# Own rows loaded into the gather buffer, and a gather that adds to them, in rounds 4 to 6 of a graph network

## The diff under test

In rounds 4 to 6 the sync queue loads the own rows of a tile into the gather buffer (even pairs use `g_src`, odd pairs `g_dst`, so that there are four buffers for the two tiles of two pairs), and the gather, released by that load, adds the source rows to what the buffer holds. TensorE transposes the buffer once; the transposes of the own rows and the add on VectorE go, and the matmul reads the scan's output. For the sum over a run to hold the own row once, the tables are scaled to zero at slots that end no run (`c3` and `dv2e`, set up once).

```diff
-            selfs = {3: (0, 1, 2), 4: (3,), 5: (4,), 6: (5,), 7: (6, 3)}
+            selfs = {3: (0, 1, 2), 7: (6, 3)}
...
+                    if r in (4, 5, 6):
+                        if not (isinstance(k, int) and k < 2):
+                            wait(sp, "e_T", 2 * r * PAIRS + g - 4, sep=True)
+                        transfer(sp, sum_all[part.odd][b], edge_rows(table[r - 1], g), got_fill[part.odd][b])
...
+            def gather(dst, src, index, sm, op=ALU.bypass):
                 for j in range(J):
                     pool.indirect_dma_start(
                         out=dst[:, j, :], out_offset=None, in_=src,
-                        in_offset=bass.IndirectOffsetOnAxis(ap=index[:, j:j + 1], axis=0)
+                        in_offset=bass.IndirectOffsetOnAxis(ap=index[:, j:j + 1], axis=0), compute_op=op
                     ).then_inc(sm, 16)
...
+                    elif r in (4, 5, 6):
+
+                        pool.wait_ge(got_fill[q][b], LOAD * Parts(r, k).fills)
+                        gather(sum_all[q][b], table[r - 1], column(index, g), got_sum[q][b], ALU.add)
...
-                        wait_dma(pe, got_self[b], 3 * PAIRS + (r - 4) * PAIRS + k + 1, LOAD)
-                        to_cols(r_bank(r, b), lambda j: self_in[0][b][:, j, :]).then_inc(s["e_self_T"], 1)
+                        buf = (g_src, g_dst)[part.odd]
+                        wait_dma(pe, got_sum[part.odd][b], part.fills, 16 * J)
...
-                        wait(pe, "self_add", 2 * (K - 4 * PAIRS) + b)
-                        by_rows(e_bank(r, b), run_self[b], w_gcn[r - 4][:, :]).then_inc(s["e_rows"], 1)
+                        wait(pe, "scan", G)
+                        by_rows(e_bank(r, b), run[b], w_gcn[r - 4][:, :]).then_inc(s["e_rows"], 1)
...
-                    by_col(e_out[b], e2[b], "dv2", g, ACT.Relu if r < 6 else ACT.Copy
+                    by_col(e_out[b], e2[b], "dv2e" if r < 6 else "dv2", g, ACT.Relu if r < 6 else ACT.Copy
...
+            st.inc(v.tensor_tensor(col["dv2e"][:, :], col["dv2"][:, :], col["ends"][:, :], ALU.mult))
...
-                    if r in (4, 5, 6):
-                        q = 2 * (K - 4 * PAIRS) + b
-                        wait(dve, "scan", G)
-                        wait(dve, "e_self_T", q)
-                        v.tensor_tensor(run_self[b][:, :], ps[r_bank(r, b)][:, 0:C], run[b][:, :], ALU.add
-                                        ).then_inc(s["self_add"], 1)
```

More of the change, by code:

```diff
@@ L112, in gnn_kernel @@
         src_i, dst_i, slot_or_zero, slot_or_local, out_row = (t[0:P, :] for t in index_of.values())
-        names = ("srcp1 j1 tile1 cnt sq1 dv1 rcnt deg dv2 cnt16 c3 c7 d7 e7 f7 dstf tmpa tmpb own").split()
+        names = ("srcp1 j1 tile1 cnt sq1 dv1 rcnt deg dv2 cnt16 c3 c7 d7 e7 f7 dstf tmpa tmpb own ends dv2e").split()
         col = {n: sb(f"col_{n}", [P, T]) for n in names}
@@ L173, in gnn_kernel @@
         xdT = pair_of("xdT", [128, C])
-        run_self = xdT
         self_in = [g_dst, loc[1], loc[2]]
@@ L219, in gnn_kernel @@
             "u_step z_step z_step2 u_step2 u_var u_std u_scl x_out_rdy loc1_ps loc1_sb loc2_ps loc2_sb v_rdy "
-            "e_T e_self_T e_dT_sb scan self_add e_rows e_mean e_ps_free e_var e_std e_rdy e_scaled e_biased e_shift e_w e_vv "
+            "e_T e_dT_sb scan e_rows e_mean e_ps_free e_var e_std e_rdy e_scaled e_biased e_shift e_w e_vv "
             "step0 step3 step7 step8 "
@@ L229, in gnn_kernel @@
         got_prep = pair_sem("got_prep")
+        got_fill = [pair_sem(f"got_fill{q}") for q in range(2)]
+        got_sum = [pair_sem(f"got_sum{q}") for q in range(2)]
+        sum_all = [g_src_all, g_dst_all]
         got_w = pair_sem("got_w")
@@ L290, in gnn_kernel, with __init__ @@
         class Parts:
-            def __init__(self, r, k, like=None):
+            def __init__(self, r, k, like=None, step=0):
                 self.r, self.k, self.like = r, k, like
+                self.odd = (k if like is None else like) % 2
+                done = ((PAIRS + 1) // 2, PAIRS // 2)[self.odd]
+                self.fills = step + ((k if like is None else like) // 2 + 1 + (r - 4) * done)
                 at = CHAIN.get(r)
@@ L348, in rounds @@
                         k = step * by + (peeled + i)
-                        body(r, k, Parts(r, k, peeled + i))
+                        body(r, k, Parts(r, k, peeled + i, step))
                 if finish:
@@ L443, in loads @@
                             wait(sp, "e_w", 2 * g - 3, sep=True)
-                        elif r != 4 or not isinstance(k, int) or k:
-                            wait(sp, "e_self_T", 2 * (r - 4) * PAIRS + g - 2, sep=True)
                         for i, t in enumerate(selfs[r]):
@@ L494, in _ @@
                         k = step * by + (peeled + i)
-                        loads(r, k + 1, Parts(r, k + 1, peeled + i + 1))
+                        loads(r, k + 1, Parts(r, k + 1, peeled + i + 1, step))
                         stores(r, k, Parts(r, k, peeled + i))
@@ L548, in _ @@
             pool.wait_ge(s["setup_in"], n_setup_in[0])
-            def gather(dst, src, index, sm):
+            def gather(dst, src, index, sm, op=ALU.bypass):
                 for j in range(J):
@@ L694, in edge_in @@
                         wait(pe, "scan", G - before)
-                    wait_dma(pe, got_src[b], K + 1, 16 * J)
-                    to_cols(e_bank(r, b), lambda j: g_src[b][:, j, :]).then_inc(s["e_T"], 1)
+                    buf = g_src
                     if r in (4, 5, 6):
-                        wait_dma(pe, got_self[b], 3 * PAIRS + (r - 4) * PAIRS + k + 1, LOAD)
-                        to_cols(r_bank(r, b), lambda j: self_in[0][b][:, j, :]).then_inc(s["e_self_T"], 1)
+                        buf = (g_src, g_dst)[part.odd]
+                        wait_dma(pe, got_sum[part.odd][b], part.fills, 16 * J)
+                    else:
+                        wait_dma(pe, got_src[b], (K if r < 4 else K - 3 * PAIRS) + 1, 16 * J)
+                    to_cols(e_bank(r, b), lambda j: buf[b][:, j, :]).then_inc(s["e_T"], 1)
                 def edge_out(b):
@@ L874, in gathered @@
                     wait(pe, "xg_sb", 2 * k + b - 1)
-                    wait_dma(pe, got_src[b], 8 * PAIRS + k + 1, 16 * J)
+                    wait_dma(pe, got_src[b], 5 * PAIRS + k + 1, 16 * J)
                     to_cols("e", lambda j: g_src[b][:, j, :]).then_inc(s["xg_T"], 1)
@@ L1082, in edge_1 @@
                     if r == 7:
-                        wait_dma(act, got_self[b], 6 * PAIRS + 2 * (k + 1), LOAD)
+                        wait_dma(act, got_self[b], 3 * PAIRS + 2 * (k + 1), LOAD)
                         if not isinstance(k, int):
@@ L1225, in _ @@
             st.inc(v.tensor_tensor(col["tmpa"][:, :], dst_i[:, :], next_i[:, :], ALU.not_equal))
+            st.inc(v.tensor_tensor(col["ends"][:, :], dst_i[:, :], next_i[:, :], ALU.not_equal))
             st.inc(v.tensor_scalar(centre_i[:, :], centre_i[:, :], NB - 1, None, ALU.bitwise_and))
@@ L1373, in _ @@
             st.wait()
-            st.inc(v.tensor_scalar(col["c3"][:, :], col["c3"][:, :], 0.25, None, ALU.mult))
+            st.inc(v.tensor_tensor(col["dv2e"][:, :], col["dv2"][:, :], col["ends"][:, :], ALU.mult))
+            st.inc(v.scalar_tensor_tensor(out=col["c3"][:, :], in0=col["c3"][:, :], scalar=0.25,
+                                          in1=col["ends"][:, :], op0=ALU.mult, op1=ALU.mult))
             st.inc(v.tensor_scalar(col["e7"][:, :], col["e7"][:, :], (1 - ALPHA) ** 2, None, ALU.mult))
@@ L1627, in result_stats @@
                     q = Steps(dve, s["step8"], 2 * J - 1, g)
-                    wait_dma(dve, got_self[b], 8 * PAIRS + k, LOAD)
+                    wait_dma(dve, got_self[b], 5 * PAIRS + k, LOAD)
                     wait(dve, "run_T", g)
```

## What the kernel has to compute

```python
def _gcn_norm(edge_index, n):
    src, dst = (edge_index[0], edge_index[1])
    loop = jnp.arange(n, dtype=src.dtype)
    src_a = jnp.concatenate([src, loop])
    dst_a = jnp.concatenate([dst, loop])
    deg = jax.ops.segment_sum(jnp.ones_like(dst_a, dtype=jnp.float32), dst_a, num_segments=n)
    dinv = jnp.where(deg > 0, jax.lax.rsqrt(deg), 0.0)
    norm = dinv[src_a] * dinv[dst_a]
    return (src_a, dst_a, norm)
def _propagate(h, src_a, dst_a, norm, n):
    return jax.ops.segment_sum(h[src_a] * norm[:, None], dst_a, num_segments=n)
def gcn_layer(h, W, b):
    return _propagate(h @ W, src_a, dst_a, norm, n) + b
h = jax.nn.relu(gcn_layer(x, W1, b1))
h = jax.nn.relu(gcn_layer(h, W2, b2))
h = gcn_layer(h, W3, b3)
```

## Where the time went without the edit

| what | before |
|---|---|
| time, median of 3 (lowest to highest) | 4049.46 us (4042.97 to 4060.78) |
| the profiled execution: time, span | 4052.31 us, 4050.5 us |
| busy: TensorE, VectorE, ScalarE, GpSimd | 2824.0, 3139.4, 2199.5, 2210.9 us |
| first add of own rows in round 4 | at 2038.6 us |
| first and last such add of a tile B in round 6 | at 2909.9 and 3157.8 us |
| stretch 2400 to 2800 us (400 us), busy: TensorE, VectorE, ScalarE, GpSimd | 343.82, 332.72, 344.39, 189.56 us |
| stretch 3100 to 3400 us (300 us), busy: the same | 120.35, 215.80, 152.86, 185.49 us |

### Profiler output for the unedited kernel

The page is one execution under the profiler, slowest core; times in us unless marked ns, Lnnn a source line. Parts: engine busy times, 40 slices in busy tenths (PEclk is TensorE's granted clock), DMA queues, the critical chain, the costliest instruction groups (busy, mean ns, idle before and its releaser), DMA issues.

```text
span 4050.5 us, 78069 instructions
## 1 busy us (share of the span) xinstructions
PE 2824.0 (70%) x16100; PEld 2209.1 (55%) x16100; DVE 3139.4 (78%) x10303; ACT 2199.5 (54%) x5721; POOL 2210.9 (55%) x2216
## 2 busy tenths in 40 slices
PE   4997888888888888322488888888765423366665
PEld 4996666656665665222266665666555322244443
DVE  6888888859996998677688986888655588677665
ACT  0005777767776777211289987988744555311111
POOL 1006777745553554555445543554477565477776
PEclk9558999999999999555599998999867655587777
DMA  4434767776666665999845554555455565433332
GB/s 89 92 81 124 191 190 189 193 172 154 150 147 124 147 149 140 164 174 167 167 138 160 164 157 126 162 161 154 137 153 151 143 159 151 126 99 96 98 98 78
DMA packets 784256, 578.65 MB, mean 143 GB/s; under 512 B 85579, under 2 KB 698795, under 8 KB 784090
## 3 DMA queue, kind: packets, MB, share of 16 engines
q1 hardware_dynamic: 713770, 435.25, 38.5%
q0 software_dynamic: 70400, 142.50, 19.1%
HBM read 335.72 MB, written 243.51 MB: 143 GB/s over the span
## 4 chain that ended last, share of the span: by engine, by line
DVE 25%; POOL 21%; issue 19%; ACT 14%; PE 12%; DMA 4%; SPq 3%; DVEq 1%; ACTq 1%; POOLq 0%
POOL g_src L552 12%; POOL g_dst L552 5%; POOL out_dram L606 4%; DVE run L1434 4%; ACT x_out L929 3%; ACT e_out L929 3%; DMA loc<-table 3%; DVE z_st L1383 3%; SPq L279 2%; DVE u_st L1383 2%; DVE v_sb L1478 2%; ACT e L929 2%; DVE v_sb L1475 2%; PE ps_e L662 2%; PE ps_h L662 2%
## 5 line engine op out<-in xcount | busy, mean ns | idle before, releaser
L552 POOL DMA_INDIRECT g_src<-table,index_slot_or_local x1000 | 998.0, 998 | 798.3 <-PE ps_e L628 393.4
L552 POOL DMA_INDIRECT g_src<-table,index_slot_or_zero x600 | 592.8, 988 | 552.8 <-PE ps_e L628 312.1
L929 ACT ACTIVATE x_out<-v_sb,u_nb,u_rs 125x128 f32<-125x128 f32 x1000 | 411.7, 495 | 0.0
L552 POOL DMA_INDIRECT g_src<-in_x_dram,index_src x200 | 214.1, 1070 | 351.7 <-PE ps_xT L628 263.3
L1434 DVE TENSOR_TENSOR_SCAN run<-mask,run,ps_e 128x500 f32<-128x500 f32 (+1 forms) x275 | 343.9, 1251 | 80.0 <-PE ps_e L628 47.8
L633 PE MATMUL ps_r<-ident,run 128*125 128x128 f32 x600 | 126.3, 343 | 388.8 <-DVE run L1434 386.8
L633 PEld LDWEIGHTS ps_r<-ident,run 128*125 128x125 f32 x600 | 96.5, 229 | 451.6 <-DVE run L1434 338.9
L761 PE MATMUL ps_h<-x2T,w_gcn 128*128 128x500 f32 x500 | 265.1, 612 | 63.4 <-ACT x2T L929 47.6
L628 PE MATMUL ps_e<-ident,g_src 125*128 125x125 f32 x1300 | 230.5, 307 | 109.8 <-DMA g_src<-table,index_slot_or_local 96.5
L639 PEld LDWEIGHTS ps_h<-w_gcn,h2T 128*125 128x125 f32 x2000 | 256.3, 193 | 70.5 <-issue 67.1
L628 PEld LDWEIGHTS ps_e<-ident,g_src 125*128 125x128 f32 x1300 | 174.1, 161 | 192.1 <-issue 107.0
(11 more groups left out here) (256 smaller groups left out, 7649.7 us busy)
## 6 DMA issues: line engine op xcount, KB each, us to landing
table<-e_out SPq DMA_DIRECT2D x400, 224.0 KB
g_dst<-table SPq DMA_DIRECT2D x300, 224.0 KB
x_in<-in_x_dram SPq DMA_DIRECT2D x200, 224.0 KB
out_dram<-x_out SPq DMA_DIRECT2D x200, 224.0 KB
table<-loc SPq DMA_DIRECT2D x150, 224.0 KB
loc<-table SPq DMA_DIRECT2D x150, 224.0 KB
g_src<-table,index_slot_or_local POOLq DMA_INDIRECT x1000
work<-in_dst_ext_dram SPq DMA_DIRECT2D x50, 250.5 KB
```

Source lines behind the costliest of these rows:

```text
L552: pool.indirect_dma_start(out=dst[:, j, :], out_offset=None, in_=src, in_offset=bass.IndirectOffsetOnAxis(ap=index[:, j:j + 1], axis=0)).t ...
L929: return nc.scalar.activation(out_, in_, func, bias=bias, scale=scale)
```

## Timing with the edit

Change in run time: +14.1%.

The kernel takes 4625.95 us (median; 4611.45 to 4646.23) against 4052.36 us of the kernel before in the same runs: ratio 1.1413, 95% interval 1.1376 to 1.1449, so 14% slower.

The account below looks back on a forecast made before the run. GpSimd was taken to bound round 6, with TensorE, VectorE and ScalarE above 80% busy in rounds 4 and 5. Round 6 +65, rounds 4 and 5 about 0, round starts +10: about +75 us, 4120 us, 8 in 10 between 4045 and 4205.

Parts of the forecast that it names:

- The direction: Whole kernel: predicted slower with chance 0.76, within 0.5% 0.12, faster 0.12.
- rounds 4 and 5 at "between -30 and +30 us": Rounds 4 and 5: saved engine time brings little, between -30 and +30 us, likeliest about 0.
- the ring spans two pairs: Rounds 4 and 5: load, gather, tile B and stores close over two pairs, about 34 us against 34.6 today.
- Round 6, forecast at +65 us: Round 6: 26 us for two pairs, 13 for one where GpSimd needed 10; about +65 us over 23 pairs.
- 1.25 us, start to start: Round 6: each gather takes 0.94 + 0.31 = 1.25 us, eight of them 10.0 us in the ring.
- Three round starts at +10 us: Each of three round starts waits for a load before its first gather: +10 us together.
- The way to the other side: Shorter ring than read: rounds 4 and 5 give back the add, GpSimd still bounds round 6; kernel about 3990 us.
- the 68 us allowed there: Rounds 4 and 5, if the ring is shorter: the removed add is given back, 1.36 us for each of 50 pairs.

## Looking back

### Why the prediction was wrong, and in part right

The main cause of the 14%: in rounds 4 and 5 the change closed a ring over every single pair. Rounds 4 and 5 lost 439 of the 571 us. With the loads of the own rows issued one pair earlier, and nothing else changed, the kernel took 4128 us in place of 4626 and those rounds took 16.6 us a pair in place of 26, less than the 17.4 before. Part of the loss, 97 us of the 439, is a dearer gather inside the ring: with gathers that copy and the ring still closed, rounds 4 and 5 took 1211 us in place of 1308.

**The direction** was forecast (slower), and its reason, that the gather now follows a load which stands behind stores. The size was not: 4120 us was forecast, with 4205 as the upper end of the range, and 4626 was measured.

**The step that failed: rounds 4 and 5 at "between -30 and +30 us".** The prediction saw that the load for pair k+1 stands behind the stores of pair k-1, and concluded that the ring spans two pairs, 34 us against 34.6 available. It did not follow what those stores wait for. The last scaling of tile B of pair k-1 is in ScalarE's program behind operations of pair k. The first of them is a ReLU whose matmul stands in TensorE's program behind the transposes of pair k's tile A, and these wait for pair k's gather. So the load for pair k+1 hangs on the gather of pair k, and a ring read as 34 us for two pairs is one of 26 us for each. Moving that one scaling ahead of the ReLU, with the loads left in their place, brought the kernel to 4246 us; moving it ahead of the scaling of tile A only, still behind the ReLU, left it at 4514 us. The size of the two-pair ring was off as well: with the scaling moved ahead of the ReLU, two pairs took about 35.8 us inside rounds 4 and 5. The 34.6 us set against the ring is an average that holds the rounds' starts and ends; inside a round two pairs took 32.5 us before. So those two rounds were still 76 us longer than before, outside the 30 us forecast.

The trace of before held this. Its timeline in round 5:

```profile
2643.76 0.85 SPq L279 DMA_DIRECT2D g_dst<-table  x2
...
2647.76 0.41 PEld L628 LDWEIGHTS ps_r<-ident,g_dst 125*128 125x128 f32 x4 [0.33 <-DMA g_dst<-table]
2647.76 0.65 PE L628 MATMUL ps_r<-ident,g_dst 125*128 125x125 f32 x4
...
2652.87 0.68 DVE L1441 TENSOR_TENSOR xdT<-ps_r,run 128x500 f32<-128x500 f32 x1
...
2656.07 1.28 ACT L929 ACTIVATE e_out<-e,col_dv 125x128 f32<-125x128 f32 x4
...
2657.48 0.83 SPq L279 DMA_DIRECT2D table<-e_out  x2
...
2660.25 0.85 SPq L279 DMA_DIRECT2D g_dst<-table  x2
```

The load of a pair's own rows (tile A) starts at 2643.76, and TensorE waits 0.33 us for it at 2647.76. The add that needs these rows comes at 2652.87 in VectorE's order, then tile A's product, then, behind tile A's scaling, the last scaling of tile B of the previous pair (2656.07), its store, and at 2660.25 the next pair's load. So the ring over one pair was there, with the gather beside it, and with 4.5 us to spare at one place: the transposes of the own rows end at 2648.41, and the add comes at 2652.87. The change put 9.7 us of gathers and landing into it (2604.54 to 2614.25 in a pair of the kernel after).

**Round 6, forecast at +65 us, measured at +132.** The cost of the ring over two pairs came as forecast where it could be seen by itself: with gathers that copy, the change cost this round 65 us (352 against 287), and its third to 24th pairs took 13.0 us on average, as forecast, where they took 10.4 before. What was mis-sized is the gather. It was taken at 1.25 us, start to start, as before; adding makes it 1.84, and eight of them 14.7 us a pair. GpSimd then sets the round. With adding gathers put into the kernel before, and nothing else of the change, round 6 took 114 us more.

**Three round starts at +10 us** were not seen: GpSimd stood idle 31, 24 and 24 us before its first gather of the three rounds, and after the change 36, 21 and 20 us.

**The way to the other side**, about 3990 us if the ring stayed open and round 6 at its old length, was close to what the kernel does without both costs: loads a pair earlier and gathers that copy took 4021 us, a ratio of 0.9942 (0.9920 to 0.9963). The removed add and transposes were worth 32 us in rounds 4 and 5, half of the 68 us allowed there. ScalarE kept all its work and was busy 281 of 300 us in round 5; that it is the limit there is argued, not shown.

The Trainium skill, "DMA: Bandwidth & Descriptors", section "SWDGE vs HWDGE vs iDMA", has accumulation during a DMA on the GpSimd path alone. The trace agrees as far as it goes: every adding gather is issued from GpSimd, and the price of the add shows on it, 1.54 us for each gather in place of 0.94.

### What to carry to other kernels

Before a wait is put ahead of a producer, follow the ring through every engine's program order, not only through the data: an operation of the previous iteration that an engine does late, behind a waiting operation of this one, turns a ring over two iterations into one over a single iteration. An engine that idles between waits and one that runs ahead of need are spare only as long as nothing on the critical ring depends on them. Folding an add into a gather moved its price here to the engine that issues the gather; look whether some stage is bound by that engine.

### What the runs showed of the hardware

- A gather that adds occupies GpSimd for 1.54 us where one that copies takes 0.94, for the same 128 rows (125 of the tile and padding). The 600 adding gathers bring 67,200 more packets (137,600 against 70,400), 112 each, with no more megabytes. With the loads issued a pair earlier, the DMA engines' busy share from 2500 to 2800 us was 0.76 with adding gathers and 0.58 with copying ones, both at 166 GB/s. None of this slowed rounds 4 and 5 by itself: with adding gathers put into the kernel before, they took 441 and 430 us against 434 and 435.
- The waits also cost TensorE its clock: the granted share fell from 0.98 and 0.97 in rounds 4 and 5 to 0.78 and 0.76. Within one pair of the kernel after (columns: stretch, its length, busy of TensorE matmuls and weight loads, VectorE, ScalarE, GpSimd, granted clock, DMA share, GB/s):

```profile
2604.50:2614.20 9.70, 0.00 (x0) 0.00 (x0) 3.98 (x13) 3.43 (x9) 8.44 (x5) 0.55 0.62 136
2614.20:2618.90 4.70, 4.65 (x15) 3.51 (x16) 1.25 (x1) 0.68 (x1) 3.79 (x4) 0.50 0.27 33
2618.90:2622.70 3.80, 3.80 (x28) 3.27 (x27) 2.65 (x11) 2.71 (x7) 0.88 (x1) 0.96 0.23 28
```

TensorE ran no matmul in the first stretch, was busy throughout the second with half its clock granted, and had 0.96 of it in the third. Two groups of the same two matmuls, the first behind this wait:

```profile
2615.13 1.88 PE L775 MATMUL ps_h<-x2T,w_gcn 128*128 128x500 f32 x2
...
2622.75 1.00 PE L775 MATMUL ps_h<-x2T,w_gcn 128*128 128x500 f32 x2
```

They are 1.88 and 1.00 us, near the ratio of the two levels of 1.2 and 2.4 GHz, so the matmuls behind this wait lengthen the ring once more. The Trainium skill, "TensorE: Matmul & The Clock Gate", Part 1, describes these two levels; the trace agrees with them.
